# A two-layer decoder on one core: two streams of whole rounds, and cross attention with the keys on the partitions

**Trace summary.** The page is one execution under the profiler, slowest core; times in us unless marked ns, Lnnn a source line. Parts: engine busy times, 40 slices in busy tenths (PEclk is TensorE's granted clock), DMA queues, the critical chain, the costliest instruction groups (busy, mean ns, idle before and its releaser), DMA issues.

```text
span 723.2 us, 7235 instructions
## 1 busy us (share of the span) xinstructions
PE 467.0 (65%) x2374; PEld 337.8 (47%) x2378; DVE 448.7 (62%) x1185; ACT 265.4 (37%) x568; POOL 103.4 (14%) x87
## 2 busy tenths in 40 slices
PE   4477786467999645457999645557999542348512
PEld 3256364245677433235776433236776330225411
DVE  1654653677646794686547694686557795435357
ACT  1252322412525724313434714414435713213260
POOL 4100013031000114031010114031010210120020
PEclk9876776667969956568879855569879755558755
DMA  5100000100000001000000000000000000000000
GB/s 225 44 1 0 1 1 10 44 0 1 1 0 1 1 0 30 37 0 0 0 0 0 0 0 24 0 0 0 0 0 0 0 0 24 0 0 0 1 0 15
DMA packets 4338, 8.36 MB, mean 12 GB/s; under 512 B 1120, under 2 KB 2144, under 8 KB 4192
## 3 DMA queue, kind: packets, MB, share of 16 engines
q1 hardware_dynamic: 4320, 8.14, 3.2%
HBM read 7.09 MB, written 1.05 MB: 11 GB/s over the span
## 4 chain that ended last, share of the span: by engine, by line
PE 46%; DVE 27%; ACT 14%; issue 9%; POOL 2%; POOLq 1%; DMA 1%; ACTq 0%; SPq 0%; DVEq 0%
PE bank L704 7%; PE bank L723 5%; PE bank L577 3%; PE bank L714 3%; PE bank L669 3%; PE bank L655 2%; ACT work_b L1002 2%; PE bank L786 2%; PE bank L520 2%; PE bank L625 2%; DVE work_b L1396 2%; PE bank L706 2%; DVE XB_b L1398 2%; ACT work_b L1005 2%; DVE cand L1204 1%
## 5 line engine op out<-in xcount | busy, mean ns | idle before, releaser
L723 PE MATMUL bank<-xV_a,work_a 128*128 128x18 f32 x256 | 38.7, 287 | 42.7 <-ACT work_a L958 39.2
L723 PEld LDWEIGHTS bank<-xV_a,work_a 128*128 128x128 f32 x256 | 37.3, 222 | 53.4 <-ACT work_a L958 49.3
L1063 POOL TENSOR_TENSOR rstd_b<-var_e_b,minus_half 128x4 f32<-128x4 f32 x16 | 16.2, 1014 | 255.6 <-DVE var_e_b L1138 255.6
L723 PEld LDWEIGHTS bank<-xV_b,work_b 128*128 128x128 f32 x256 | 36.0, 210 | 17.0 <-ACT work_b L958 11.0
L1272 DVE TENSOR_REDUCE xmax_b<-bank 128x8 f32<-128x512 f32 x32 | 22.1, 690 | 33.1 <-PE bank L706 33.1
L1272 DVE TENSOR_REDUCE xmax_a<-bank 128x8 f32<-128x512 f32 x32 | 22.0, 688 | 27.4 <-PE bank L706 27.1
L723 PE MATMUL bank<-xV_b,work_b 128*128 128x18 f32 x256 | 35.1, 272 | 4.3 <-ACT work_b L958 3.9
L704 PE MATMUL bank<-work_a,xQT_a 128*128 128x512 f32 x64 | 37.0, 663 | 0.8 <-ACT xQT_a L941 0.8
L704 PE MATMUL bank<-work_b,xQT_b 128*128 128x512 f32 x64 | 37.0, 663 | 0.8 <-ACT xQT_b L941 0.8
L1063 POOL TENSOR_TENSOR rstd_a<-var_e_a,minus_half 128x4 f32<-128x4 f32 x8 | 8.2, 1026 | 194.4 <-DVE var_e_a L1138 194.4
L947 ACT ACTIVATE work_a<-work_a 128x512 f32<-128x512 f32 x32 | 20.1, 627 | 35.3 <-DVE work_a L1276 35.3
(11 more groups left out here) (261 smaller groups left out, 1261.6 us busy)
## 6 DMA issues: line engine op xcount, KB each, us to landing
RD<-in_rounds SPq DMA_DIRECT2D x4, 384.0 KB, 3.1
W<-in_weights SPq DMA_DIRECT2D x1, 1280.0 KB, 8.0
RD<-in_rounds SPq DMA_DIRECT2D x4, 256.0 KB, 3.3
out<-X SPq DMA_DIRECT2D x4, 256.0 KB, 2.0
W<-in_weights SPq DMA_DIRECT2D x1, 640.0 KB, 9.1
W<-in_weights SPq DMA_DIRECT2D x1, 512.0 KB, 4.6
M<-in_mask SPq DMA_DIRECT2D x4, 128.0 KB, 3.3
ctx_b<-in_rounds SPq DMA_DIRECT2D x4, 128.0 KB, 2.0
```

The lines of the kernel that those rows point to most:

```text
L723: last = mm(bank[:, k + 3, c * 2 * (DK + 1):(c + 1) * 2 * (DK + 1)], f.prT[:, j % 2, c % 4, :], f.V[:, t // 2, c, :, :].rearrange("p a n - ...
L1063: pool.tensor_tensor(f.rstd[:, :], f.var_e[:, :], minus_half[:, :], ALU.pow).then_inc(t_.rs[n].sem, 1)
```

**Timings so far.**

- time, median of 3 (lowest to highest): 728.95 us (725.2 to 729.31)
- the profiled execution's own time: lies within the three times above (no time of its own is listed)
- span of the profiled execution: 723.2 us
- PE busy, share: 467.0 us, 65%
- DVE busy, share: 448.7 us, 62%
- ACT busy, share: 265.4 us, 37%
- POOL busy, share: 103.4 us, 14%
- chain that ended last: PE 46%, DVE 27%, ACT 14%, issue 9%
- instructions: 7235
- HBM read, written: 7.09 MB, 1.05 MB

**Reference program.**

```python
q, k, v = split(x @ Wq.T + bq), split(ctx @ Wk.T + bk), split(ctx @ Wv.T + bv)
scores = einsum('bhqd,bhkd->bhqk', q, k) / sqrt(8)
attn = softmax(where(mask, scores, -1e9))
out = merge(einsum('bhqk,bhkd->bhqd', attn, v)) @ Wo.T + bo

x = ln(x + sparse_attention(x))       # top 35 queries of each head, mean of v for the others
x = ln(x + cross_attention_0(x, ctx))
x = ln(x + gated_ff(x))               # activations quantised by token, ternary weights
x = ln(x + damped_recurrence(x))
x = ln(x + cross_attention_1(x, ctx))
x = ln(x + conv_ff(x))                # quantised, depthwise convolution of width 3, silu
```

**Patch.**

1. `Stream` takes the place of the halves: stream n has its own tiles and four PSUM banks and runs rounds n and n + 2, each whole, from sparse attention to the convolution. The code is unrolled, without loops or meetings; semaphores count on through both rounds.
2. The stages are cut into smaller pieces at each wait (`yield`). Each engine takes its pieces from stream 0, stream 1 or the preparation (2) by its own fixed row of turns.
3. Cross attention: heads in pairs lie in strips of 32 partitions. `rank` computes scores with queries on the partitions, for the maxima alone; the negated maxima are turned and added to the queries (against two rows of ones beside the keys, `pmask`); `scores` then has the keys of two heads on the partitions, so that exp reads PSUM and the values follow without a transpose of the probabilities; their result (`CU`) is turned back.
4. The masks are loaded in both layouts; weights and biases of queries and keys are padded into strips.

```diff
-            run(half_a(False), prepare(), prep=True)
-            end_round(eng, name)
-            with eng.Fori(1, ROUNDS):
-                run(half_a(True), half_b())
-                end_round(eng, name)
-            run(None, half_b())
-            end_round(eng, name)
+            def passes(s):
+                for s.turn in range(PASSES):
+                    yield from round_of(s)
+            ways = [passes(streams[0]), passes(streams[1]), prepare()]
...
+            for n in TURNS[name]:
+                next(ways[int(n)], None)
...
 # TensorE, cross attention
-                def scores(j):
...
-                    mm(bank[:, k + hf, :], f.QT[:, t * P:(t + 1) * P],
-                       f.K_bd[:, t // 2, hf * 8:(hf + 1) * 8, :].rearrange("p h k -> p (h k)"), start=True, stop=False)
-                    mm(bank[:, k + hf, :].rearrange("p (h k) -> p h k", h=8), ident_bf[:, :],
-                       f.mbias[:, t, :].unsqueeze(1).broadcast_to([P, 8, SC]), start=False, stop=True).then_inc(x.s.sem, 1)
...
+                def rank(b):
+                    for u in range(2):
...
+                        for a in range(2):
+                            for j in range(4):
+                                o = (2 * u + a) * P
+                                mm(s.bank[:, j, o:o + P], s.xQ[strip(j), a, (2 * b + u) * P:(2 * b + u + 1) * P],
+                                   s.xK[strip(j), a, b, :, :].rearrange("p i n -> p (i n)"), start=(u + a == 0), stop=False)
...
+                    for j in range(4):
+                        last = mm(s.bank[:, j, :].rearrange("p (u m n) -> p u m n", u=2, m=4), ident_bf[:, :],
+                                  s.mbias[:, 2 * b:2 * b + 2, :].unsqueeze(2).broadcast_to([P, 2, 4, SC]), start=False, stop=True)
...
+                def scores(b):
+                    for a in range(2):
+                        for j in range(4):
+                            mm(s.bank[:, j, a * S:(a + 1) * S], s.xK[strip(j), a, b, :, :].rearrange("p i n -> p (i n)"),
+                               s.xQ[strip(j), a, b * S:(b + 1) * S], start=(a == 0), stop=False)
...
+                    for j in range(4):
+                        last = mm(s.bank[:, j, :].rearrange("p (a n) -> p a n", a=2), ident_bf[:, :],
+                                  s.mbias_t[:, b, :].unsqueeze(1).broadcast_to([P, 2, S]), start=False, stop=True)
...
+                    for a in range(2):
+                        for j in range(4):
+                            last = mm(s.bank[32 * j:32 * j + 32, b, a * S:(a + 1) * S], s.xV[:, b, 4 * a + j, :], s.PT[:, b, j, a * S:(a + 1) * S], start=True, stop=True)
...
 # ScalarE
-                    fn(f.pr[:, j % 2, :], f.sm[:, j % 2, :, :].rearrange("p h k -> p (h k)"), ACT.Exp, scale=SCALE).then_inc(x.exp.sem, 1)
+                        fn(s.PT[:, b, 2 * g:2 * g + 2, :], s.bank[:, 2 * g:2 * g + 2, :], ACT.Exp, scale=SCALE).then_inc(x.exp.sem, 1)
...
 # VectorE
-                    red(f.max[:, j, :], sc, AX.X, ALU.max).then_inc(x.mx.sem, 1)
...
-                    tt(f.sm[:, j % 2, :, :], sc, f.max[:, j, :].unsqueeze(2).broadcast_to([P, 8, SC]), ALU.subtract).then_inc(x.sub.sem, 1)
...
+                        red(s.xmax[:, b, :, 2 * g:2 * g + 2, 16:18].rearrange("p m j i -> p j m i"),
+                            s.bank[:, 2 * g:2 * g + 2, :].rearrange("p j (m i n) -> p j m i n", m=4, i=2), AX.X, ALU.max, negate=True).then_inc(x.mx.sem, 1)
...
+                    tt(q, s.bank[:, 2 + b, :].rearrange("p (a n) -> p a n", a=2), q, ALU.add).then_inc(x.ad.sem, 1)
```

More of the change, by code:

```diff
@@ L83, with __init__, steps, turns @@
 N_ROUND = TOK + TOK + NB * 2 * SC
-class Step:
[L89 to L108, removed]
+class Line:
+    def __init__(self, sem, owner=None, unit=1):
+        self.sem, self.owner, self.unit, self.total = sem, owner, unit, 0
+    def steps(self, *counts):
+        made = []
+        for n in counts:
+            made.append(Step(self, self.total))
+            self.total += n
+        return made
+    def turns(self, n):
+        pair = [Step(self, self.total, 2, k) for k in (0, 1)]
+        self.total += 2 * n
+        return pair
+class Step:
+    def __init__(self, line, first, stride=1, later=0):
+        self.line, self.sem, self.first, self.stride, self.later = line, line.sem, first, stride, later
+    def by(self, k, turn=None):
+        line = self.line
+        if turn is None:
+            turn = line.owner.turn if line.owner else 0
+        return line.unit * (line.total * turn + self.first + self.stride * (k - 1) + 1 + self.later)
+def decoder(nc, consts, weights, biases, samples, rounds, mask0, mask1, mask0_t, mask1_t, out):
     with ExitStack() as ctx:
@@ L111, in sb, with line @@
             return ctx.enter_context(nc.sbuf_tensor(name, shape, dt))
+        def line(name, owner=None, unit=1):
+            return Line(ctx.enter_context(nc.semaphore(name)), owner, unit)
         def step(name, per=1, unit=1):
-            return Step(ctx, nc, name, per, unit)
+            return line(name, None, unit).steps(per)[0]
         bank = ctx.enter_context(nc.psum_tensor("bank", [P, 8, 512], F32))
[L118 to L122, removed]
         C = sb("C", [P, N_CONST])
-        W = sb("W", [P, N_WEIGHT])
+        FF_AT = WEIGHT["gate"][0]
+        with nc.sbuf_tensor("att_split_1", [P, NB, 2, CH * D], F32R) as att_spare:
+            pass
+        FFW = sb("FFW", [P, N_WEIGHT - FF_AT])
+        W = sb("W", [P, FF_AT])
         BI = sb("BI", [P, N_BIAS])
@@ L261, in decoder @@
[L261 to L265, removed]
-        cv, th2, h2 = (work[:, 2048 * k:2048 * (k + 1)].rearrange("p (b c n) -> p b c n", b=NB, c=FC) for k in range(3))
-        h2abs = half[1].XB[:, :, :].rearrange("p t d -> p (t d)").rearrange("p (b n) -> p b n", b=NB)
@@ L272, in decoder @@
+        streams = [Stream(0), Stream(1)]
         w_in = step("w_in", 4, 16)
@@ L374, in tail_stages @@
-        def tail_stages(n, attention=True):
-            return [f"{s}{n}" for s in (["turn", "turned", "out"] if attention else ["out"]) + ["sum", "power", "norm"]]
-        def tile_stages(h):
-            return [f"scores{h}"] + [f"{s}{h}_{j}" for j in range(2 * NT) for s in ("probs", "values")]
-        A_STAGES = (["keys0", "project", "sample", "sample_keys", "centre", "measure", "candidates", "top_k", "slots", "hot", "gather", "turn_hot",
-                     "attend"] + [f"attend_{j}" for j in range(6)] + ["values", "scatter"] + tail_stages(0, False) +
-                    ["feat0", "query0"] + tile_stages(0) + tail_stages(1))
@@ L399, in decoder, with out_bank @@
-        P_STAGES = ["abs", "angle", "trig", "logit", "sum"] + [f"double{k}" for k in range(8)] + ["round0", "round1", "clamp"]
-        def merged_prep():
-            order = []
-            for k, stage in enumerate(A_STAGES):
-                order += [(0, stage)]
-                order += [(1, s) for i, s in enumerate(P_STAGES) if PREP_FROM + i * PREP_EVERY == k]
-            return order
-        def run(a, b, prep=False):
-            order = [(h, s) for h, s in (merged_prep() if prep else merged()) if (a, b)[h]]
-            at = [a and next(a, None), b and next(b, None)]
-            for h, s in order:
-                while at[h] == s:
-                    at[h] = next((a, b)[h], None)
-            assert not at[0] and not at[1], at
+        def out_bank(n, b):
+            if n == 2:
+                return 3
+            if n in (1, 4, 5):
+                return 2 + b
+            return 1 - b
@@ new lines, in after, with program @@
+        def after(eng, step, k, turn=None):
+            eng.wait_ge(step.sem, step.by(k, turn))
+        def program(name, round_of, prepare):
+            def passes(s):
+                for s.turn in range(PASSES):
+                    yield from round_of(s)
+            ways = [passes(streams[0]), passes(streams[1]), prepare()]
+            for way in ways:
+                next(way, None)
+            for n in TURNS[name]:
+                next(ways[int(n)], None)
+            assert all(next(way, "end") == "end" for way in ways), name
@@ new lines, in _ @@
+            load_context(s1, 1)
+            load_words(s1, 1)
+            sp.dma_start(W[:, cut:FF_AT], weights[:, cut:FF_AT]).then_inc(w_in_b.sem, 16)
+            for s in streams:
+                load_masks(s, s.n)
+            for turn in range(1, PASSES):
+                for s in streams:
+                    after(sp, s.a_xs, 1, turn - 1)
+                    after(sp, s.tails.xb[0], 1, turn - 1)
+                    after(sp, s.cross[0].mb, 2, turn - 1)
+                    load_words(s, 2 * turn + s.n)
+                for s in streams:
+                    after(sp, s.cross[1].v, 1, turn - 1)
+                    after(sp, s.cross[1].mb, 2, turn - 1)
+                    load_context(s, 2 * turn + s.n)
+                    load_masks(s, 2 * turn + s.n)
+                for s in streams:
+                    store(s, turn - 1)
@@ L503, in _ @@
```

(176 more changed lines are left out.)

1516 lines of the change are left out of this document (762 added, 754 removed).

**Predicted.** No engine is full; TensorE and VectorE wait on each other through short dependent steps. Four overlapped rounds 642 us, plus 30 for lone streams, minus 68 for attention, give 604, said as 600 us; 8 chances in 10 between 550 and 650.

**After the run.**

| | before | after |
|---|---|---|
| time, median | 728.25 us (725.2 to 729.31, 4 runs) | 630.54 us (628.78 to 632.63, 4 runs) |
| profiled execution: own time, span | span 723.2 us | 630.62 us, span 628.8 us |
| mean granted TensorE clock | 0.733 | 0.755 |

What follows compares the result with a forecast made beforehand.

Steps and rivals of the forecast that it cites:

- The order: Whole kernel: two streams of two whole rounds overlap nearly throughout, 642 us instead of 723 us, plus 30 us.
- the pace of a merged stretch: Stretch with both halves side by side, 160.5 us, the work of one whole round; four rounds cost about 642 us.
- 30 us for the offset of the streams: Start and end of the kernel: some 100 us in all with one stream alone, doing less per microsecond, adds 30 us.
- The attention: Cross attention: 20 us of TensorE and 9 us of VectorE less per merged stretch; 17 us of it shows, 68 us total.
- 80 us of TensorE and 35 us of VectorE: Cross attention: net 80 us off TensorE; some 35 us off VectorE, which drops three quarters of the subtraction and keeps the maxima.
- scores and values at half: Cross attention on TensorE: scores twice but in four strips abreast, values in four column strips; if overlapped, about half.
- masks 26 us more: Cross attention on TensorE: the mask products double, 26 us more.
- the chain of one attention: One cross attention from end to end: stays about as long, so only part of the engines' savings shows.
- The sum of 604 us: Whole kernel: 642 + 30 - 68 = 604 us, given as 600 us.
- The other side: Whole kernel: serial strips and fixed rows of turns make four stretches of 184 us, 737 us, so 740 us; no chance given.
- The first half: Cross attention: strips of 32 rows don't run abreast, raising TensorE by some 40 us, 10 us per stretch.
- Its second half: Fixed rows of turns, made for other durations, let late pieces of one stream hold back the other, 8% of each stretch.

Runs made afterwards that it cites:

- better rows: Changed kernel with only its rows of turns remade by a list scheduler from rounded trace durations, then small moves shortening the computed length: 593.86 us.
- two poor common lists: One list of whole stages for all engines, from the changed kernel's stage start times: 759.44 us; with the old attention, its stages spread evenly, 807.21 us.

**Why the prediction held in its total, and where its parts were off.**

**The main cause of the 98 us gained** is twofold: the rounds now overlap nearly throughout, each engine taking the pieces of two streams by a row of its own, and cross attention occupies TensorE and VectorE for less. Under rows of turns made by one method for both, streams and rows with the old attention took the kernel from 728.4 to 671.2 us (57 us), and the new attention from there to 593.9 us (77 us). The division is rough, as in the first of the two one stream still ran alone for the last 60 us or so and in the second both ended nearly together. The change itself stands at 630.5 us: its own rows of turns give back 36.7 us against the better rows made by that method.

**The order.** Forecast: the four rounds at the pace of a merged stretch, 642 us, plus 30 us for the offset of the streams, so 672 us with the old attention. Measured so: 671.2 us. That the two agree within 1 us is partly luck: the forecast supposed 100 us of one stream alone, under these rows it was some 60 us, and the rest went slower than supposed. Under the rows of the change stream 1 is alone for the last 87.8 us. How much of the 57 us comes from the overlap of whole rounds and how much from rows of each engine's own was not separated with the old attention. With the new one, an improved common list of whole stages took 662.1 us, the rows of the change 630.5 us with as late a second stream, and the better rows 593.9 us with both ending together; without any overlap of rounds it took 898.3 us.

**The attention.** Forecast: 68 us off the time, from 80 us of TensorE and 35 us of VectorE. Measured: 77 us under rows made by one method (some of it may be order), 48 us under two poor common lists; under the rows of the change itself its share was not measured. The forecast's total for TensorE was near (its groups fell by 84 us, its whole busy time by 66), but its terms do not give it: scores and values at half, 76 us less, and masks 26 us more make 50 us, and 80 was taken. The errors cancelled. Scores and values were said to fall to about half; they fell from 147.8 to 58.9 us, to 40%. The mask products were to rise by 26 us and rose by 12 (37.9 us after, 25.9 before). The padded queries were left out (10.2 us before, 25.9 after), and so was the exchange of the transposes of the probabilities, 44.2 us, for turns of 21.6 us. VectorE lost 52 us in all, of them 33 by the subtraction and 6 by the maxima. That the chain of one attention would stay as long was right: 30.3 us before, 31.8 after, with nothing beside it.

**The step that missed** is what the sum left out: how good the fixed rows of turns are. The sum of 604 us is that of a good order, and with better rows alone the changed kernel took 593.9 us. The rows in the change cost 36.7 us against these, and the forecast of 600 us came out 30 us short. It shows at the end: in the last 87.8 us VectorE was busy for 42.9 us, with better rows for 67.4 of the last 91.6 us; before that, after the first 60 us, it was busy for 66% of the time in both. Whether under the rows of the change the attention or the order fell short of its term stays open, as no run has the old attention under them.

**The other side** was given as 740 us, from strips that don't run abreast and from rows that let one stream hold back the other. The first half is refuted: with all strips on the same 32 partitions the scores and values took 242.0 us instead of 58.9 and the kernel 819.7 us, so the four strips run in the time of one. It was also priced too low: TensorE's time was to rise by some 40 us; with all strips in one place it was 606.9 us, against 467.0 in the kernel before, and the kernel took longer than the 740 us given. The Trainium skill, "TensorE: Matmul & The Clock Gate", section "Measured speedup vs the span model", has 3.07 times for four row tiles of 32 rows and 512 columns. The rows here, of 128 and 256 columns in fp32, show 4.1 and 4.2 times, and for this kernel that decides. Its second half is a real risk, as an order alone can cost more than the whole gain: under a common list merged from start times the changed kernel took 759.4 us, slower than before.

**What to carry to other kernels.**

Where two streams share engines that take their instructions in order, the order in which each engine takes them can be worth as much as the arithmetic: here the same instructions took 594, 631, 662 and 759 us. Give each engine its own order, let both streams end together, and look at the last stretch first: a lone stream there is time that a better order gives back. Compare two forms of a stage only under orders made for each by the same method, and look whether both orders came out alike: here one left a stream alone for some 60 us, and under the other both ended nearly together.

**What the runs showed of the hardware.**

**TensorE's time is not a constant of the kernel.** For the same matmuls its busy sum was 473.3 us with one round at a time (granted clock 0.675), 400.6 us in the change (0.755) and 369.6 us with the better rows (0.783). Of these three, the denser the order, the higher the granted clock was, and the less busy time the same work took. The clock alone would bring 473.3 us down to 423 us at 0.755 (an estimate, as if all of it went with the clock), so part of the difference stays open. Nor does a busy TensorE as such get a high clock: with the scores and values of all strips on the same 32 partitions it was busy for 74% of the span, at 0.706. In the change the granted clock is 0.77 while both streams run and 0.58 in the last stretch, where one is alone.

**Strips help on both sides of the array, in fp32 too.** Four row strips of 32 partitions took 20.9 and 21.8 us where the same matmuls on one strip took 85.9 and 92.3 us, and four column strips 16.2 us against 63.8.

**An operation of VectorE with both inputs in SBUF waits for one of GpSimd.** Two like operations of the convolution, in the last stretch of the change, in the timeline:

```profile
607.61 2.34 POOL L1159 TENSOR_TENSOR work<-work 128x1024 f32<-128x1024 f32 x1 [1.61 <-DVE work L1503]
608.12 2.91 DVE L1508 SCALAR_TENSOR_TENSOR work<-work 128x1024 f32<-128x1024 f32 x1 [0.66 <-ACT work L1070]
...
612.86 1.22 DVE L1508 SCALAR_TENSOR_TENSOR work<-work 128x1024 f32<-128x1024 f32 x1
```

The first starts 0.51 us after GpSimd's and takes 2.91 us, ending 1.08 us after GpSimd's end at 609.95; the second, with GpSimd idle, takes 1.22 us. The Trainium skill, "SBUF — State Buffer", section "SBUF: two separate sides", has the port that the two engines share as an exclusive lock that the first holds for its whole instruction, for such an operation of VectorE while the one of GpSimd reads SBUF too. By that rule, the trace agrees. The kernel before has the same pair in each of its four rounds: 2.92 us, then 1.21 or 1.22 us. It is small here: the eight operations take 11.4 us in the change and took 16.5 us before.
